# A graph-attention layer: closing arithmetic of a pass moved from VectorE to GpSimd, and ten own-mask groups a pass

### Which function is being tuned?

```python
h_prime = (x @ weight.T).reshape(n, heads, f_out)
alpha_src = jnp.sum(h_prime * att_src, axis=-1)
alpha_dst = jnp.sum(h_prime * att_dst, axis=-1)
C = alpha_src[None, :, :] + alpha_dst[:, None, :]
adj_t = adj_matrix.T[..., None]
tau = adj_t * jnp.exp(jnp.maximum(0.2 * C, C))
att_weights = tau / jnp.sum(tau, axis=1, keepdims=True)
z = jnp.einsum('mnh,nhf->mhf', adj_t * att_weights, h_prime)
x = _layernorm(x + z.reshape(n, heads * f_out) + bias, axis=-1)
```

### What does the change do?

GpSimd weighs the second branch, adds the branches, divides and adds the residual in every pass but the last, on all blocks of the pass with one instruction each; it also normalises the rows of every chunk but the last. VectorE keeps the reciprocal (now at group 12) and the statistics (now at groups 18 to 21). The groups with a flat mask of their own go from every fourth to every third of the first 31, from 8 to 10 in each pass from the third on, and VectorE's share of the compares is set anew for these passes: from 48 to 50 a pass in odd passes, from 46 to 48 in even ones, of 128; ScalarE takes the rest.

```diff
@@ -106,7 +106,7 @@
 
     def split(k, g):
 
-        return k >= 2 and g % 4 == 1
+        return k >= 2 and g % 3 == 1 and g < NG - 1
 
     def splits_before(i):
 
@@ -130,9 +130,10 @@
 
         if k == 0:
             return 2 if g < EARLY else 1
-        if g % 2 or g == 4:
-            return 2 if k % 2 and g == 21 or k == 1 and g % 8 == 5 else 1
-        return 1 if k % 2 == 0 and g == 16 else 2
+        if k == 1:
+            return 2 if g % 2 == 0 and g != 4 or g % 8 == 5 else 1
+
+        return 1 if split(k, g) or g in ((5, 12, 20, 30) if k % 2 else (5, 9, 14, 18, 20, 30)) else 2
 
     with ExitStack() as ctx:
         def sb(name, shape, dt):
@@ -314,6 +315,30 @@
                 return pair_done, pairs_before(k) - k + n + 1
             return slot_free, NG * (k + 1)
 
+
+        def branch(js, s):
+            return stage[:, js, :, s]
+
+        def weigh(engine, k, js):
+            hs = slice(half_of(k) * HP, half_of(k) * HP + HP)
+            b = start_of(chunk(k))
+            f = flat_w[:, b + js.start:b + js.stop, hs].unsqueeze(3)
+            return engine.tensor_tensor(branch(js, 1), branch(js, 1),
+                                        f.to_broadcast([P, js.stop - js.start, HP, W]), ALU.mult)
+
+        def add_branches(engine, js):
+            return engine.tensor_tensor(branch(js, 0), branch(js, 0), branch(js, 1), ALU.add)
+
+        def divide(engine, js):
+            z = branch(js, 0)[:, :, :, 0:FO]
+            return engine.tensor_tensor(z, z, den_inv[:, js].to_broadcast([P, js.stop - js.start, HP, FO]),
+                                        ALU.mult)
+
+        def add_residual(engine, k, js):
+            hs = slice(half_of(k) * HP, half_of(k) * HP + HP)
+            xv = x_res[:, js].rearrange("p j (h f) -> p j h f", h=H)[:, :, hs]
+            return engine.tensor_tensor(xv, xv, branch(js, 0)[:, :, :, 0:FO], ALU.add)
+
         block = ctx.enter_context(nc.Block())
 
         @block.sync
@@ -402,16 +427,46 @@
 
                     pool.wait_ge(masks_ready, UNIT * (u - AHEAD) + 1)
                 load_adj(0, u)
-            for c in range(1, NCH):
-                for u in range(UPC):
-                    if c == 1:
-
-                        pool.wait_ge(products_ready, 2 * part_of(1, u * UNIT * G) + 2)
-
-
-                    pool.wait_ge(slot_free, NG * (2 * c - 1) + 3 * u + UNIT)
-                    load_adj(c, u)
-                inverse_std(c - 1, slice(0, BLOCKS[c - 1]))
+            def load_later(c, u):
+                if c == 1:
+
+                    pool.wait_ge(products_ready, 2 * part_of(1, u * UNIT * G) + 2)
+
+
+                pool.wait_ge(slot_free, NG * (2 * c - 1) + 3 * u + UNIT)
+                load_adj(c, u)
+
+            def finish_pool(k, g):
+
+
+                c = chunk(k)
+                js = slice(0, blocks_of(k))
+                if g == 0:
+                    pool.wait_ge(bank_free, pairs_before(k + 1))
+                    weigh(nc.gpsimd, k, js).then_inc(weighed, 1)
+                    pool.wait_ge(weighed, k + 1)
+                    add_branches(nc.gpsimd, js).then_inc(branches_added, 1)
+                if g == 8:
+                    pool.wait_ge(den_inverted, k + 1)
+                    divide(nc.gpsimd, js).then_inc(divided, 1)
+                    pool.wait_ge(xres_loaded, 16 * (c + 1))
+                    pool.wait_ge(divided, k + 1)
+                    add_residual(nc.gpsimd, k, js).then_inc(y_ready, 1)
+                if k % 2 and g == 18:
+                    inverse_std(c, js)
+                    pool.wait_ge(rstd_ready, c + 1)
+                    for j in range(blocks_of(k)):
+                        last = nc.gpsimd.tensor_scalar(x_res[:, j], x_res[:, j], mv[:, j, 0:1], rstd[:, j],
+                                                       ALU.subtract, ALU.mult)
+                    last.then_inc(out_ready, 1)
+
+
+            for k in range(1, NPS):
+                for g in range(NG):
+                    finish_pool(k - 1, g)
+                    c, n = (k + 1) // 2, g + (NG if k % 2 == 0 else 0) - UNIT
+                    if c < NCH and n >= 0 and n % 3 == 0 and n // 3 < UPC:
+                        load_later(c, n // 3)
             for s, js in enumerate(SIDES):
                 inverse_std(NCH - 1 + s, js)
 
@@ -661,8 +716,6 @@
 
 
 
-            def branch(js, s):
-                return stage[:, js, :, s]
 
             def add_halves(k, n):
 
@@ -675,28 +728,8 @@
                     last = nc.vector.tensor_tensor(z, z, extra_halves(js)[:, :, :, 0], ALU.add)
                 return last
 
-            def weigh(k, js):
-                hs = slice(half_of(k) * HP, half_of(k) * HP + HP)
-                b = start_of(chunk(k))
-                f = flat_w[:, b + js.start:b + js.stop, hs].unsqueeze(3)
-                return nc.vector.tensor_tensor(branch(js, 1), branch(js, 1),
-                                               f.to_broadcast([P, js.stop - js.start, HP, W]), ALU.mult)
-
-            def add_branches(js):
-                return nc.vector.tensor_tensor(branch(js, 0), branch(js, 0), branch(js, 1), ALU.add)
-
             def invert(js):
                 return nc.vector.reciprocal(den_inv[:, js], branch(js, 0)[:, :, :, FO:W])
-
-            def divide(js):
-                z = branch(js, 0)[:, :, :, 0:FO]
-                return nc.vector.tensor_tensor(
-                    z, z, den_inv[:, js].to_broadcast([P, js.stop - js.start, HP, FO]), ALU.mult)
-
-            def add_residual(k, js):
-                hs = slice(half_of(k) * HP, half_of(k) * HP + HP)
-                xv = x_res[:, js].rearrange("p j (h f) -> p j h f", h=H)[:, :, hs]
-                return nc.vector.tensor_tensor(xv, xv, branch(js, 0)[:, :, :, 0:FO], ALU.add)
 
             def block_stats(js):
                 for j in range(js.start, js.stop):
@@ -722,38 +755,19 @@
 
                 nb = blocks_of(k)
                 c = chunk(k)
-                js = slice(0, nb)
-                if g == 6:
-                    dve.wait_ge(bank_free, pairs_before(k + 1))
-                    weigh(k, js).then_inc(weighed, 1)
-                if g == 8:
-                    dve.wait_ge(weighed, k + 1)
-                    add_branches(js).then_inc(branches_added, 1)
-                if g == 9:
+                if g == 12:
                     dve.wait_ge(branches_added, k + 1)
-                    invert(js).then_inc(den_inverted, 1)
-                if g == 10:
-                    dve.wait_ge(den_inverted, k + 1)
-                    divide(js).then_inc(divided, 1)
-                if g == 12:
-                    dve.wait_ge(xres_loaded, 16 * (c + 1))
-                    dve.wait_ge(divided, k + 1)
-                    add_residual(k, js).then_inc(y_ready, 1)
+                    invert(slice(0, nb)).then_inc(den_inverted, 1)
                 if k % 2 == 0:
                     return
-                if g == 14:
+                if g == 18:
                     dve.wait_ge(y_ready, k + 1)
                     block_stats(slice(0, nb // 2))
-                if g == 16:
+                if g == 20:
                     block_stats(slice(nb // 2, nb)).then_inc(bn_done, 1)
-                if g == 18:
+                if g == 21:
                     dve.wait_ge(bn_done, c + 1)
-                    block_means(js).then_inc(mv_ready, 1)
-                if g == 24:
-                    dve.wait_ge(rstd_ready, c + 1)
-                    normalise(slice(0, nb // 2))
-                if g == 26:
-                    normalise(slice(nb // 2, nb)).then_inc(out_ready, 1)
+                    block_means(slice(0, nb)).then_inc(mv_ready, 1)
 
             early_compares(len(early) - 6)
             dve.wait_ge(exps_ready, 1)
@@ -787,12 +801,12 @@
                 for n in range(js.start // 2, js.stop // 2):
                     last = add_halves(LAST, n)
                 link(last)
-                link(weigh(LAST, js))
-                link(add_branches(js))
+                link(weigh(nc.vector, LAST, js))
+                link(add_branches(nc.vector, js))
                 link(invert(js))
-                link(divide(js))
+                link(divide(nc.vector, js))
                 dve.wait_ge(xres_loaded, 16 * NCH)
-                link(add_residual(LAST, js))
+                link(add_residual(nc.vector, LAST, js))
                 link(block_stats(js))
                 block_means(js).then_inc(mv_ready, 1)
             for s, js in enumerate(SIDES):
```

### What did one profiled run look like?

How to read it: one execution, slowest core, us unless ns; L and a number is a source line. 1 busy time by engine, 2 the same in 40 slices (tenths; PEclk the granted TensorE clock), 3 DMA queues, 4 the chain that set the end, 5 groups by cost and what they waited for, 6 DMA issues and landing times.

```text
span 1424.6 us, 59092 instructions
## 1 busy us (share of the span) xinstructions
PE 1360.8 (96%) x27550; PEld 1351.8 (95%) x27550; DVE 1362.9 (96%) x1700; ACT 1367.5 (96%) x1240; POOL 134.9 (9%) x136
## 2 busy tenths in 40 slices
PE   6877999999999999999999999999999999999996
PEld 5877999999989999999999999999999999999996
DVE  6999989999999999999999999999999999899997
ACT  4899999999999999999999999999999999999995
POOL 1100110200001100101000002000002000012000
PEclk9999999999999999999999999999999999999999
DMA  9994999458779358899268889278888276785200
GB/s 194 179 195 126 168 135 157 91 128 80 67 98 136 88 126 84 70 124 121 79 144 73 73 124 128 67 147 72 104 100 127 71 125 57 91 128 103 81 3 17
DMA packets 91069, 152.50 MB, mean 107 GB/s; under 512 B 3772, under 2 KB 78152, under 8 KB 90824
## 3 DMA queue, kind: packets, MB, share of 16 engines
q0 software_dynamic: 59136, 67.12, 53.4%
q1 hardware_dynamic: 31376, 80.75, 16.3%
q10 hardware_dynamic: 312, 0.86, 0.2%
HBM read 332.73 MB, written 17.31 MB: 246 GB/s over the span
## 4 chain that ended last, share of the span: by engine, by line
PE 55%; ACT 38%; DVE 4%; issue 2%; DMA 1%; SPq 0%; POOLq 0%; DVEq 0%; POOL 0%; ACTq 0%
ACT masks_raw L452 37%; PE psum L865 35%; PE psum L869 13%; PE psum L874 7%; DVE masks_raw L524 1%; DVE masks_raw L650 1%; ACT vals L429 1%; DVE flat L608 0%; DMA drow<-first_dst_scores_dram 0%; DMA vals<-in_xT_dram 0%; ACT stage L460 0%; PE psum L834 0%; DMA first_dst_scores_dram<-drow 0%; DVE x_res L713 0%; DVE stage L672 0%
## 5 line engine op out<-in xcount | busy, mean ns | idle before, releaser
L865 PE MATMUL psum<-vals,masks_raw 128*128 128x132 f16 (+1 forms) x16384 | 1337.2, 213 | 43.1 <-DVE masks_raw L650 29.9
L452 ACT ACTIVATE masks_raw<-drow,s_steep 128x1280 fp8e4<-128x1280 f32 (+2 forms) x1139 | 1327.1, 1260 | 27.4 <-DMA drow<-first_dst_scores_dram 17.9
L865 PEld LDWEIGHTS psum<-vals,masks_raw 128*128 128x128 fp8e4 x16384 | 1180.9, 96 | 49.9 <-issue 26.9
L869 PE MATMUL psum<-vals,adj 128*128 128x132 f16 x5376 | 960.6, 221 | 0.9 <-issue 0.9
L650 DVE TENSOR_TENSOR masks_raw<-masks_raw,adj 128x2560 uint16<-128x2560 uint16 (+2 forms) x448 | 612.6, 1368 | 9.6 <-issue 9.6
L524 DVE TENSOR_SCALAR masks_raw<-drow,s_neg 128x1280 fp8e4<-128x1280 f32 (+2 forms) x653 | 523.4, 827 | 15.1 <-PE psum L874 13.4
L869 PEld LDWEIGHTS psum<-vals,adj 128*128 128x128 fp8e4 x5376 | 517.5, 96 | 0.3 <-issue 0.3
L874 PE MATMUL psum<-vals,flat 128*128 128x66 f16 x3712 | 234.8, 192 | 1.7 <-issue 1.7
L874 PEld LDWEIGHTS psum<-vals,flat 128*128 128x128 fp8e4 x3712 | 225.2, 96 | 2.3 <-issue 2.2
L388 POOL DMA_DIRECT2D adj<-in_adj_dram x112 | 92.7, 829 | 1158.8 <-PE psum L874 902.4
L874 PE MATMUL psum<-vals,adj 128*128 128x66 f16 x1920 | 190.7, 192 | 0.0
(11 more groups left out here) (63 smaller groups left out, 142.4 us busy)
## 6 DMA issues: line engine op xcount, KB each, us to landing
adj<-in_adj_dram POOLq DMA_DIRECT2D x80, 640.0 KB, 11.0
vals<-vals_dram SPq DMA_DIRECT2D x48, 792.0 KB, 4.9
drow<-dst_scores_dram SPq DMA_DIRECT2D x10, 1280.0 KB, 11.0
vals_dram<-vals SPq DMA_DIRECT2D x16, 792.0 KB, 7.1
adj<-in_adj_dram POOLq DMA_DIRECT2D x16, 512.0 KB, 8.8
adj<-in_adj_dram POOLq DMA_DIRECT2D x16, 384.0 KB, 25.6
vals<-in_xT_dram SPq DMA_DIRECT2D x8, 512.0 KB, 7.3
x_res<-in_x_dram SPq DMA_DIRECT2D x5, 640.0 KB, 10.7
```

What stands on the lines that cost most here:

```text
L452: last = nc.scalar.activation(masks[:, i % RING, h, t, 0:width(k)], d[:, h], ACT.Sigmoid, scale=STEEP, bias=s_steep[:, n, hh:hh + 1], satu ...
L865: nc.tensor.matmul(psum[:, bank, o:o + w], masks[:, i % RING, h, t, js], vals[:, n, h, 0:w], start=n == 0 and o == 0, stop=False, skip_gro ...
L869: return nc.tensor.matmul(o, adj8[:, n, js], vals[:, n, :, VA:VT], start=False, stop=n == NT - 1, skip_group_check=True)
```

### What were the times without the change?

| what | us |
|---|---|
| median of three runs | 1425.3 |
| the profiled execution: its own time, its span | 1426.4, 1424.6 |
| busy: TensorE, VectorE, ScalarE, GpSimd | 1360.8, 1362.9, 1367.5, 134.9 |
| VectorE: ANDs (448), compares (653), exclusive-ors (96) | 612.6, 523.4, 137.9 |
| VectorE: weigh, add branches, divide, add residual (15 each) | 11.1, 11.1, 10.8, 10.8 |
| VectorE: normalise (64 blocks) | 17.6 |
| ScalarE: compares (1139), mean 1.26 each | 1327.1 |
| chain that ended last | TensorE 55%, ScalarE 38%, VectorE 4% |

### What was expected?

TensorE, VectorE and ScalarE, each 96% busy, were taken to bind together. With VectorE's load level and the others some 25 us lighter, VectorE would win back 15 to 25 us of waiting: 1410 us, range 1394 to 1475 us.

### Did it help?

Slower: a run takes 1.6% more time than it did.

The changed kernel takes 1448.4 us (median of four runs, 1447.91 to 1450.28) against 1425.6 us before: a ratio of 1.016, with a 95% interval of 1.0139 to 1.018. It is about 23 us slower, where 1410 us was forecast.

What follows compares the result with a forecast made beforehand.

Steps and rivals of the forecast that it cites:

- VectorE's load was to stay within 1 us: In the long run of passes, moved work leaving VectorE and new exclusive-ors (34 us) and compares (20 us) nearly cancel.
- the term for the 55 us: Work leaving VectorE: weighing, adding, dividing and residual over 13 passes, about 40 us, and 56 of 64 normalised blocks, 15 us.
- GpSimd's access would hardly slow VectorE: Beside GpSimd's operations VectorE is little blocked: longest AND 1.50 us against a median of 1.48; likeliest case, 1410 us.
- full blocking would give about 1480 us: GpSimd's long operations stop VectorE while they run: 38,000 moved elements at 0.285 us per 128, about 85 us.
- VectorE would win back 15 to 25 us of waiting: With ScalarE and TensorE some 25 us lighter, VectorE alone binds and regains the time it waits for them.
- ScalarE and TensorE get lighter by 29 and 24 us: ScalarE loses 24 compares at about 1.26 us; TensorE gains from own-mask blocks at 0.12 us instead of 0.17 to 0.18.

### Why was the prediction wrong?

**The main cause.** The kernel got 23 us slower because GpSimd's weighing, adding, dividing and residual stopped VectorE for longer than VectorE had needed to do them itself, so the room that the new mask groups and compares were to fill never came free. With the four steps put back on VectorE, and the rest of the change kept, the kernel took 1433.0 us instead of 1448.4. ANDs and compares were 49 us shorter in all, while the steps themselves take VectorE about 40 us; its busy time fell by 17 us, although it did them itself again. With only the moves, and the old groups and shares, the kernel took 1429.4 us against 1426.1 before; with only the new groups and shares, 1444.9 us. So the 23 us are 19 us for new work on a full VectorE and 3 us for a move that was to make room for it.

**VectorE's load was to stay within 1 us: 55 us out, 54 us in.** This step failed, at the term for the 55 us. What came in was there: VectorE was busy 1408.4 us instead of 1362.9 with the new groups and shares alone. What left came back inside other instructions, 53 us of it in 52 ANDs and compares: in the changed kernel the 2560-element AND averaged 1540 ns instead of 1482, the ten-block compare 932 instead of 883, and VectorE was busy 1416 us.

**That GpSimd's access would hardly slow VectorE.** This was the likeliest case of the forecast, and it failed. It was read from GpSimd operations on ten elements, beside which the longest AND took 1.50 us. Such operations held VectorE for next to nothing. Operations on 640 or 660 elements did hold it: in the changed kernel an AND that met one took 2.62 us instead of 1.48, and a compare 1.94 us instead of 0.88, about 1.1 us of delay each. With the same operations cut to one block of each pass, ANDs and compares were back at 1488 and 888 ns on the mean, none was more than 0.3 us longer than its median, and the kernel took 1422.9 us.

The page "SBUF — State Buffer" of the Trainium skill, section "Who interferes with whom", says that a VectorE instruction with two SBUF inputs contends with a GpSimd instruction that reads SBUF, and that the order of issue decides which of the two is blocked. The trace of the changed kernel agrees with it for the ANDs, which have two such inputs: one that was running when GpSimd's weighing began kept its 1.48 us, and the 22 that were stretched all began after the operation that they met. The 30 stretched compares read one tensor and one number per partition and were delayed by as much, so two tensors are not needed for such a delay here.

**That full blocking would give about 1480 us.** This was named as the strongest way to the other side, and its mechanism was right for the four sums; its size was off. It put 85 us of blocking on VectorE from all moved elements, by the price of one 128-element operation of another kind; some 69 us of that fall to the sums, and measured were 49 us. Normalising, which is 56 operations, blocked almost nothing: with it on GpSimd and the sums on VectorE, compares averaged 889 ns, against 885 with all closing work on VectorE, some 4 us in all. Normalising on GpSimd, with the statistics a few groups later and GpSimd's loads issued between its new steps, was even worth 12 us (1444.9 to 1433.0 us).

**That VectorE would win back 15 to 25 us of waiting once the others were lighter.** This step failed as well. With the sums cut to one block, VectorE was busy 1370 us, 7 us more than before, with ScalarE 26 us and TensorE 21 us lighter, and the kernel took 1422.9 us against 1426.1: 3 us. Between 50 and 1400 us VectorE still idled 30 us of 40. It waited for ScalarE's copies out of PSUM at the turns of the passes, for freed masks, and in short gaps ahead of its ANDs; what sets those gaps was not tried. So even with nearly no blocking the forecast of 1410 us would have been missed.

**That ScalarE and TensorE get lighter by 29 and 24 us.** This held nearly: with the sums cut to one block they were 26 and 21 us lighter in busy time. In the changed kernel neither is what binds, since VectorE is busy 100% of every window of 100 us from 700 to 1400 us. TensorE's busy time fell by only 3 us there, at a granted clock of 0.977 instead of 0.991. The clock was 0.982 with the new groups and shares alone, so most of the fall was there without the moved operations; what sets it was not separated.

### What carries over to other kernels?

Work moved to GpSimd beside a full VectorE has to be priced by what it takes from VectorE's other instructions: compare the mean and the longest of the same instruction before and after, not only the busy time of the operations moved. A small GpSimd operation in the old trace says nothing of a long one; look for one of like size and like inputs, or run the move alone before filling the room that it is meant to make. When three engines are equally full, lightening two of them can buy little: here it bought 3 us, because the third still waited at the hand-overs.

### What was not expected of the hardware?

Normalising one block of 128 elements took 3.38 us on GpSimd beside a full VectorE, and an operation on two tensors of 640 or 660 elements 1.7 to 2.5 us. The short one took far longer for its size, yet cost VectorE hardly anything: with 56 of them in the kernel and the sums on VectorE, the longest AND was 1.51 us. The operations on two tensors were quicker, and cost VectorE about 1.1 us each. For these the delay went with the size: it was 0.6 to 0.7 us with six blocks, 1.1 to 1.2 us with ten, and about 0.1 us at most with one. Why normalising costs VectorE so little was not separated; it differs in size, in operation and in the number of tensors read.
